# Two-layer mixed-expert feed-forward on one core: order of the first loads, shape of the filler products, place of one weight split and of the last tile's halves

## The diff under test

Six edits. The first tile of x comes in two halves of 512 columns, the second half behind weight piece 0, and pieces 0 and 1 are both queued in front of the conditioning's pack; the splits of x and the waits of `main(0, ...)` follow the halves. ScalarE splits the high part of piece 1 before the first Gelu, and VectorE the low part of piece 3 before the conditioning's softmax. The filler is 11 products 512 columns wide where it was 24 of 128 columns, on a block of ones that GpSimd sets in `weights` (overwritten later by the second tile of x). On TensorE the first two steps of `main(0, 0, 0)` stand in front of `cond(0)`. At the hand-over, ScalarE does `tw_high(2)` in front of the high part of piece `N1 + 6` instead of behind it. In the last tile all of bank 2 and its experts' product come first, then bank 3's eight steps and its product, and the transposition of `hw` stands behind five steps of bank 2 instead of seven.

```diff
--- before.py
+++ after.py
@@ -103,6 +103,7 @@
         part_h, part_l = part[:, 0, 0:BG * ZW], part[:, 1, 0:BG * ZW]
         yh, yl = (part[:, s, :].rearrange("p (k n) -> p k n", k=3) for s in range(2))
         X0 = 3 * J * 2 * BANK0
+        wide = weights[:, X0 - 512:X0]
         xs = weights[:, X0:X0 + 4 * D].rearrange("p (b s j t) -> p b s j t", b=2, s=2, j=J)
         x_hl = [(xs[:, 0, 0], xs[:, 0, 1]), (xs[:, 1, 0], xs[:, 1, 1]),
                 (lhs_h[:, 0], lhs_l[:, 0]), (lhs_h[:, 1], lhs_l[:, 1])]
@@ -199,6 +200,7 @@
         xt_in, xr0_in, xr12_in, bias_ld = pair("xt_in"), pair("xr0_in"), pair("xr12_in"), pair("bias_ld")
         last_in = sem("last_in")
         x_hi, x_lo = sem("x_hi"), sem("x_lo")
+        first_in, first_hi, first_lo = sem("first_in"), sem("first_hi"), sem("first_lo")
         wsum_done, wsum_ready = sem("wsum_done"), sem("wsum_ready")
         biased0, biased12 = sem("biased0"), sem("biased12")
         row_ready0, row_ready12 = sem("row_ready0"), sem("row_ready12")
@@ -232,6 +234,10 @@
         y_done, y_read, stored = sem("y_done"), sem("y_read"), pair("stored")
         last_stored = pair("last_stored")
 
+        def first_x(h):
+
+            return xo[:, 0, 512 * h:512 * h + 512].rearrange("p (j t) -> p j t", j=4)
+
         def later(t, n):
 
             return not isinstance(t, int) or t >= n
@@ -386,10 +392,11 @@
                 src = cond_rows.rearrange("b o -> (b o)")[bass.ts(t, P)]
                 sp.dma_start(bias_in[:, u, :], src.unsqueeze(0).to_broadcast([P, P])).then_inc(bias_ld[u], 16)
 
-            load_xt(0, 0)
+            sp.dma_start(xo[:, 0, 0:512], a["xt"][0:P, 0:512]).then_inc(first_in, 16)
             chunk(0)
+            sp.dma_start(xo[:, 0, 512:D], a["xt"][0:P, 512:D]).then_inc(xt_in[0], 16)
+            chunk(1)
             sp.dma_start(cbuf[:, 0:CPACK], a["cpack"]).then_inc(cond_in, 16)
-            chunk(1)
             load_xt(1, 1)
             chunk(2)
             chunk(3)
@@ -568,6 +575,7 @@
         @block.gpsimd
         def _(pool):
             pool.memset(f32(ones[:, :]), 1.0).then_inc(zeroed, 1)
+            pool.memset(f32(wide), 1.0).then_inc(zeroed, 1)
             pool.memset(eps[:, :], LN_EPS).then_inc(zeroed, 1)
             pool.memset(f32(mix_hl[:, :, :, :]), 0.0).then_inc(zeroed, 1)
             pool.memset(count[:, :], 0.0).then_inc(zeroed, 1)
@@ -705,14 +713,17 @@
                 act.wait_ge(var_ready, t + 1)
                 act.activation(sc[:, 0:1], mv[:, 1:2], ACT.Sqrt, bias=eps[:, 0:1]).then_inc(std_ready, 1)
 
-            act.wait_ge(zeroed, 2)
+            act.wait_ge(zeroed, 3)
             act.activation(sc[:, 7:8], eps[:, :], ACT.Gelu).then_inc(tables, 1)
-            x_high(0, 0, 0)
+            act.wait_ge(first_in, 16)
+            act.activation(x_hl[0][0][:, 0:4, :], first_x(0), ACT.Copy).then_inc(first_hi, 1)
             split_hi(0)
+            act.wait_ge(xt_in[0], 16)
+            act.activation(x_hl[0][0][:, 4:8, :], first_x(1), ACT.Copy).then_inc(x_hi, 1)
+            split_hi(1)
             act.wait_ge(cond_in, 16)
             act.wait_ge(cond_pe, 1)
             act.activation(h1, ps[:, BC[0], 0:B], ACT.Gelu, bias=cb0).then_inc(cond_act, 1)
-            split_hi(1)
             x_high(1, 1, 0)
             act.wait_ge(cond_pe, 2)
             act.activation(h2, ps[:, BC[1], 0:B], ACT.Gelu, bias=cb1).then_inc(cond_act, 1)
@@ -837,12 +848,12 @@
             y_high(TILES - 1, 2)
             split_hi(N1 + 5)
             z_high(1)
-            split_hi(N1 + 6)
 
             def phase_b(t, u, it):
                 if before_end(t, 2):
                     tw_high(t + 2)
                 if at(t, 0):
+                    split_hi(N1 + 6)
                     split_hi(N1 + 7)
                 q_copy(t)
                 soft_exp(t)
@@ -938,16 +949,21 @@
 
             MIX_LINKS, ROUTE_LINKS = 3, 14
             A_LINKS = MIX_LINKS + ROUTE_LINKS
-            x_low(0, 0)
+            dve.wait_ge(first_hi, 1)
+            dve.tensor_tensor(x_hl[0][1][:, 0:4, :], first_x(0), f32(x_hl[0][0][:, 0:4, :]),
+                              ALU.subtract).then_inc(first_lo, 1)
             split_lo(0)
+            dve.wait_ge(x_hi, 1)
+            dve.tensor_tensor(x_hl[0][1][:, 4:8, :], first_x(1), f32(x_hl[0][0][:, 4:8, :]),
+                              ALU.subtract).then_inc(x_lo, 1)
             split_lo(1)
             x_low(1, 1)
             split_lo(2)
+            split_lo(3)
             dve.wait_ge(cond_pe, 3)
             dve.tensor_tensor(lg, ps[0:B, BC[0], 64:64 + KATT], cb2, ALU.add).then_inc(cond_dve, 1)
             dve.wait_ge(cond_dve, 1)
             dve.tensor_reduce(am[:, 0:1], lg, X, ALU.max, negate=True).then_inc(cond_dve, 1)
-            split_lo(3)
             dve.wait_ge(cond_act, 3)
             restart(0)
             link(dve.tensor_reduce(am[:, 1:2], ex, X, ALU.add))
@@ -968,7 +984,7 @@
             x_low(3, 3)
             split_lo(5)
             y_low(1, 0)
-            dve.wait_ge(zeroed, 4)
+            dve.wait_ge(zeroed, 5)
             restart(2)
             mix_matrix(0, 0)
             split_lo(6)
@@ -1210,7 +1226,7 @@
 
 
                 for _ in range(n):
-                    pe.matmul(ps[:, BC[1], 384:512], ones[:, :], ones[:, :], start=True, stop=True,
+                    pe.matmul(ps[:, BC[1], :], ones[:, :], wide, start=True, stop=True,
                               skip_group_check=True)
 
 
@@ -1249,7 +1265,10 @@
 
             def main(t, b, k, j0=0, j1=J):
                 slot = y_slot(t, k)
-                if j0 == 0 and k == 0:
+                if at(t, 0) and j0 == 0 and k == 0:
+                    pe.wait_ge(first_hi, 1)
+                    pe.wait_ge(first_lo, 1)
+                elif k == 0 and (j0 == 0 or at(t, 0) and j0 == 4):
                     pe.wait_ge(x_hi, t + 1)
                     pe.wait_ge(x_lo, t + 1)
                 previous = slot_before(t, k)
@@ -1285,10 +1304,10 @@
                 split_product(ps[:, mix_bank(t, k), 0:BANK0], (mix_hl[:, b, 0, :], mix_hl[:, b, 1, :]),
                               (yh[:, slot, :], yl[:, slot, :])).then_inc(mix_done[k], 1)
 
-            pe.wait_ge(zeroed, 1)
-            keep_warm(24)
+            pe.wait_ge(zeroed, 2)
+            keep_warm(11)
+            main(0, 0, 0, 0, 2)
             cond(0)
-            main(0, 0, 0, 0, 2)
             cond(1)
             main(0, 0, 0, 2, 4)
             column_sums(0, 0, 4)
@@ -1301,7 +1320,7 @@
             cond(4)
             main(2, 2, 0)
             column_sums(1, 0, J)
-            pe.wait_ge(zeroed, 4)
+            pe.wait_ge(zeroed, 5)
             mix(0, 0, 0)
 
             def phase_a(t, b, it):
@@ -1434,15 +1453,19 @@
                     second(t, u, 2, 0, 4)
                 if nxt:
                     conv(t + 1, 1)
-                second(t, u, 2, 4, 7)
+                late = 5 if at(t, TILES - 1) else 7
+                second(t, u, 2, 4, late)
                 pe.wait_ge(hw_ready, t * 2 + 2)
                 pe.transpose(ps[:, BQ[0], 384:512], hw[:, :, :].rearrange("p e r -> p (e r)"),
                              eye[:, :]).then_inc(hw_t, 1)
-                second(t, u, 2, 7, 8)
-                second(t, u, 3, 6 if at(t, 0) else 0, 8)
+                second(t, u, 2, late, 8)
+                if not at(t, TILES - 1):
+                    second(t, u, 3, 6 if at(t, 0) else 0, 8)
                 pe.wait_ge(hw_hi, t + 1)
                 pe.wait_ge(hw_lo, t + 1)
                 for h in range(2):
+                    if at(t, TILES - 1) and h == 1:
+                        second(t, u, 3, 0, 8)
                     q = slice(512 * h, 512 * h + 512)
                     split_product(ps[:, BQ[2 + h], :], (hw_h[:, :], hw_l[:, :]), (lb1_h[:, q], lb1_l[:, q]),
                                   first=False).then_inc(y_done, 1)
```

## The computation

```python
def _L0_cond_ref(x, embedding, W0, b0, W1, b1, W2, b2, weight, bias_k):
    h = gelu(embedding @ W0 + b0); h = gelu(h @ W1 + b1)
    att = softmax(h @ W2 + b2)
    agg_w = einsum('bk,koi->boi', att, weight[..., 0]); agg_b = att @ bias_k
    return einsum('boi,bih->boh', agg_w, x) + agg_b[:, :, None]

def _L0_ffn_ref(x, ...):      # E = 8 experts, top 2, rank 16
    h = relu(layernorm(xf @ gw1.T + gb1)); gates = h @ gw2.T + gb2
    w = top-2 softmax of gates, masked where an expert has more than its capacity of rows
    return xf @ weight.T + lora(xf, lora_A, lora_B, w) / 16

def _L1_cond_ref(x, c, weight, c_weight, bias):   # grouped convolution, 9 taps, 4 groups
    return conv(x, weight) + (c @ c_weight.T)[:, :, None] + bias

def _L1_ffn_ref(x, W, b, Wq, Wk, A, Bm):
    w = softmax over experts of (x Wq . x Wk) / sqrt(32)
    return x @ W.T + b + sum over experts of w * (x A) Bm

x = x + _L0_ffn_ref(_L0_cond_ref(x, cond_128, ...), ...)
x = x + _L1_ffn_ref(_L1_cond_ref(x, cond_128, ..., fside_S_0), ...)
```

## Baseline

| what | value |
|---|---|
| time, median of 3 | 1289.77 us (1289.06 to 1290.28) |
| profiled execution: its own time, span | 1290.04 us, 1288.3 us |
| TensorE matmul busy | 1279.4 us (99%), 7223 instructions |
| VectorE busy | 714.7 us (55%) |
| ScalarE busy | 280.4 us (22%) |
| GpSimd busy | 239.1 us (19%) |
| moved by DMA | 141.55 MB, mean 110 GB/s |
| chain that ended last | TensorE 92%, VectorE 4%, DMA 1%, issue 1% |

### Profiler output for the unedited kernel

One profiled execution on the slowest core, in us unless ns is written; L12 is line 12 of the kernel. 1 busy time (PEld: TensorE's weight loads), 2 busy tenths in 40 slices (PEclk: granted clock), 3 DMA queues, 4 the chain that ended last, 5 costly groups with the idle time before them and its releaser, 6 DMA issues.

```text
span 1288.3 us, 20752 instructions
## 1 busy us (share of the span) xinstructions
PE 1279.4 (99%) x7223; PEld 1193.6 (93%) x7223; DVE 714.7 (55%) x1727; ACT 280.4 (22%) x515; POOL 239.1 (19%) x173
## 2 busy tenths in 40 slices
PE   9999999999999999999999999999999999999998
PEld 8999999999999998989889889988988988988997
DVE  6887877767777776634434444444443444344432
ACT  6323322222322234211111111111111111111110
POOL 2344522232322330001001001001100100100100
PEclk9999999999999999999999999999999999999999
DMA  8245433333333357434223323322422322342310
GB/s 292 91 133 182 147 114 109 120 128 114 118 109 112 104 195 236 121 88 119 72 71 115 91 69 104 104 69 88 119 70 84 113 80 69 106 102 70 91 47 33
DMA packets 83735, 141.55 MB, mean 110 GB/s; under 512 B 6641, under 2 KB 52081, under 8 KB 83697
## 3 DMA queue, kind: packets, MB, share of 16 engines
q1 hardware_dynamic: 83696, 141.06, 36.1%
HBM read 88.59 MB, written 52.45 MB: 109 GB/s over the span
## 4 chain that ended last, share of the span: by engine, by line
PE 92%; DVE 4%; DMA 1%; issue 1%; POOL 0%; ACT 0%; SPq 0%; DVEq 0%; POOLq 0%; ACTq 0%
PE ps L1205 28%; PE ps L1207 27%; PE ps L1206 27%; PE ps L1346 6%; PE ps L1347 2%; DMA staging<-in_w 1%; DMA z<-in_cpack 0%; DVE weights L877 0%; DVE row L910 0%; POOL mixw L581 0%; DVE part L902 0%; DVE mix_hl L887 0%; PE ps L1439 0%; DVE mixs L884 0%; PE ps L1322 0%
## 5 line engine op out<-in xcount | busy, mean ns | idle before, releaser
L1205 PE MATMUL ps<-weights,lhs_h 128*128 128x512 f32 (+2 forms) x1408 | 498.4, 354 | 0.8 <-issue 0.8
L1207 PE MATMUL ps<-weights,lhs_l 128*128 128x512 f32 (+2 forms) x1408 | 490.2, 348 | 0.0
L1206 PE MATMUL ps<-weights,lhs_h 128*128 128x512 f32 (+2 forms) x1408 | 489.1, 347 | 0.0
L1205 PEld LDWEIGHTS ps<-weights,lhs_h 128*128 128x128 f32 x1408 | 264.8, 188 | 23.9 <-issue 1.1
L1207 PEld LDWEIGHTS ps<-weights,lhs_l 128*128 128x128 f32 x1408 | 264.3, 188 | 20.8
L1206 PEld LDWEIGHTS ps<-weights,lhs_h 128*128 128x128 f32 x1408 | 264.7, 188 | 20.1
L645 POOL TENSOR_TENSOR xo<-row,wsum 128x512 f32<-128x512 f32 x60 | 76.8, 1306 | 662.4 <-DMA out_x<-xo 662.4
L1205 PE MATMUL ps<-weights 128*128 128x396 f32 x384 | 133.0, 346 | 0.0
L1206 PE MATMUL ps<-weights 128*128 128x396 f32 x384 | 132.3, 344 | 0.0
L1207 PE MATMUL ps<-weights 128*128 128x396 f32 x384 | 132.2, 344 | 0.0
L1177 DVE TENSOR_TENSOR xo<-ps,xo 128x512 f32<-128x512 f32 x64 | 43.1, 691 | 148.3 <-PE ps L1207 148.2
(11 more groups left out here) (151 smaller groups left out, 1436.0 us busy)
## 6 DMA issues: line engine op xcount, KB each, us to landing
row<-spill SPq DMA_DIRECT2D x30, 576.0 KB, 4.3
xo<-in_xt SPq DMA_DIRECT2D x32, 512.0 KB, 3.8
z<-x_round SPq DMA_DIRECT2D x64, 256.0 KB, 5.3
out_x<-xo SPq DMA_DIRECT2D x31, 512.0 KB, 2.7
x_round<-row SPq DMA_DIRECT2D x60, 256.0 KB, 2.0
row<-in_xr SPq DMA_DIRECT2D x31, 394.0 KB, 3.2
spill<-row SPq DMA_DIRECT2D x31, 394.0 KB, 4.0
staging<-in_w SPq DMA_DIRECT2D x8, 832.0 KB, 6.6
```

Of the source, the lines that this page charges most:

```text
L1205: pe.matmul(out_ap, lhs[0], rhs[0], start=first, stop=False, skip_group_check=True)
L1206: pe.matmul(out_ap, lhs[0], rhs[1], start=False, stop=False, skip_group_check=True)
L1207: return pe.matmul(out_ap, lhs[1], rhs[0], start=False, stop=last, skip_group_check=True)
```

## Timing with the edit

The kernel needs nearly the same time, 0.19% less.

| | before | after |
|---|---|---|
| time, median of 12 runs each | 1289.88 us (1288.87 to 1292.08) | 1287.1 us (1285.29 to 1290.93) |
| ratio, 95% interval | | 0.9981 (0.9973 to 0.9989) |
| span of the profiled execution | 1288.3 us | 1285.1 us |
| TensorE matmul busy | 1279.4 us | 1275.6 us |

The kernel became 2.8 us faster by the medians and 3.2 us by the two spans. The ratio is taken over all runs and is not that of the two medians, which is 0.9978. The block of ones for the wide filler is the last 512 columns of the first layer's weights, so what overwrites it later is the last weight piece of that layer and not the second tile of x. The 12 runs after lie in two clumps: eight from 1285.29 to 1287.22 us and four from 1289.43 to 1290.93 us. The clumps matter for the cause, as the experiments show.

What follows compares the result with a forecast made beforehand. TensorE was taken to bound the kernel, busy 1279.4 of 1288.3 us. Savings of 2.5 (start) + 1.3 (hand-over) + 0.2 (end) = 4.0 us gave 1289.8 - 4.0 = 1285.8 us, range 1283.8 to 1288.2 us.

Steps and rivals of the forecast that it cites:

- both main terms: The two largest savings forecast: 2.5 us at the kernel's start and 1.3 us at the hand-over.
- the 0.2%: Whole kernel: chances given were 0.80 for faster, 0.18 for within 0.2% of the old time, 0.02 for slower.
- The start, forecast 2.5 us: Kernel start: fast products from about 6.6 us, tile 1's first product from 14.28 to about 11.8 us, 2.5 us saved.
- The forecast's worst case: Start: clock low until about 12 us plus new gaps lose about 2 us, giving 1290.3 us; slower had chance 0.02.
- That VectorE's later chain moves along: After the start: VectorE's chain begins from conditioning products on TensorE, so it should move earlier too; no separate size.
- The hand-over, forecast 1.3 us: TensorE's 1.32 us idle for the gates' high part goes, as the 1.59 us weight split moves behind it: 1.3 us saved.
- The end, forecast 0.2 us: Last tile: second add still starts when its product ends; only the first store's traffic clears the last store's way, 0.2 us.

## Afterwards

### Why the prediction was near, and which steps missed

The forecast was 1285.8 us, 4.0 us less, in a range from 1283.8 to 1288.2 us; measured were 1287.1 us, 2.8 us less. The direction was right, and in the traces both main terms came within half a microsecond. For the start that was partly luck, since the forecast had only half of what makes its gain. The change came out smaller than forecast, with a ratio of 0.9981 (0.9973 to 0.9989), just inside the 0.2% that the forecast expected it to pass (by the two medians it is 0.22%).

**The main cause** has two parts, measured as a whole at the start and alone at the hand-over. At the start TensorE runs at its fast level from tile 0's first product on, and tile 1's first product moves from 14.28 to 12.23 us: 2.05 us. At the hand-over from the first layer to the second TensorE no longer waits 1.32 us for the gates' high part; with that edit alone the kernel took 1288.94 us against 1290.39 us of the kernel before in the same series. Of the other edits only the place of the conditioning's pack was tested apart: with the pack back in front of weight piece 1 the clock fell in the trace, tile 1 started at 14.39 us, and the kernel took 1288.07 us against 1290.69 us. The halves of x, VectorE's earlier split of piece 3 and the last tile's order were not run apart.

**The start, forecast 2.5 us, was 2.05 us.** The ground given was that wide filler products bring the fast level early and that TensorE then catches up with its data. The first part held: the products of 396 columns took 0.34 us each from 7.32 us on, against 0.53 us before. But the forecast took the fast level, once reached, as given, and counted the new order only for tile 0's earlier start. That was wrong: with the wide filler alone the fast level was lost again while TensorE waited for its data. The start of tile 1's first product, by filler and by order of the loads and splits:

| | narrow filler | wide filler |
|---|---|---|
| old order | 14.28 us | 14.68 us |
| new order | 15.89 us | 12.23 us |

Each cell is one trace, and the old order with the narrow filler gave 15.05 us in another one, that of the hand-over's edit alone, where the conditioning's pack came 0.44 us later. The 12.23 us stand clear of that spread; of the distance between 14.28 and 15.89 us the traces explain 0.47 us, the wait for the Gelu, and 1.0 us, the column sums that stayed slow for longer. The times say the same: 1290.13 against 1290.39 us with the wide filler alone, and 1290.1 against 1290.39 us for all edits with the narrow filler, the hand-over's included. By these medians neither edit alone gains anything. The wide filler alone raised the clock, but TensorE then idled 1.06 us for weight piece 1, and the granted clock fell back to 0.50. In four of its eleven runs the mean granted clock stayed at 1.000, and these lay at 1287.91 to 1288.65 us. The new order alone keeps the idle stretches short but leaves the products slow, and adds a wait for the Gelu. With four filler products put into the stretch of 1.06 us the clock stayed up in the trace and the wide filler did pay: tile 1 started at 13.23 us, and the median was 1288.49 against 1290.69 us. These 2.2 us are more than the 1.05 us that the trace has at tile 1, and the rest is not explained. The forecast's worst case had a low clock together with new gaps; the true link, that gaps make the clock low, was missing from it.

Two things, each of that size, stand behind the half microsecond that was missed. Tile 0 was forecast to start at 6.6 us and came at 7.07 us, as the high part of weight piece 0 was begun only at 5.04 us and its low part finished at 6.92 us. And TensorE idled 0.47 us for the conditioning's first Gelu in the middle of tile 0, a wait that the forecast named for its worst case and left out of its sum. TensorE therefore did not quite catch up; without either of the two it could have, by this count, which no run tests. Tile 1's low part was ready at 11.73 us, where 11.8 us was forecast, and its product began 0.5 us after that.

**That VectorE's later chain moves along** was nearly right. At 78 us TensorE waited 1.5 us for VectorE where it had waited 0.85 us, and the lead sank from 2.07 to 1.43 us; by the hand-over it was 2.02 us again. Of this execution's start nothing was lost in the end. What stretched the wait was not taken apart. It does not belong to the change as such: with three more filler products the wait was 0.86 us, and TensorE went on at 78.03 instead of 78.18 us, though tile 1 had started later.

**The hand-over, forecast 1.3 us, was 1.2 us** in the trace of the whole change (the lead grows from 2.02 to 3.23 us) and 1.45 us by the medians with that edit alone. From the transposition ahead of it to the experts' product the way was 4.77 us before, 3.30 us in the changed kernel and 3.29 us with that edit alone: 1.5 us less in both. The changed kernel's trace has a wait of 0.36 us for VectorE in front of the transposition that the other two do not have, and that took back 0.3 us. What had held the gates' high part was more than the 1.59 us of the weight split: ScalarE had stood idle in front of that split until 508.58 us, for the transfer of its weight piece, while the transposition had been done since 506.3 us. The weight piece's later split made nothing wait.

**The end, forecast 0.2 us, gave nothing.** The forecast saw that the second addition starts when its product ends, in both kernels, and then credited 0.2 us for the first store's traffic, an estimate that no row bore. From the last product's start to the end of the span it is 3.7 us before and after.

**From 3.2 us in the traces to 2.8 us in the medians.** The forecast summed over one execution and left out that the gain of the start is not had in every run. Eight of the changed kernel's 12 runs lie at 1285.29 to 1287.22 us; their median, 1286.7 us, is the 3.2 us below the kernel before. The other four lie at 1289.43 us and above. Three of them had a mean granted clock of 0.997 or 0.998, which fits a clock that fell again after the filler. By my estimate a mean of 0.997 over 1290 us loses 0.003 x 1290 = 3.9 us, 0.998 loses 2.6 us and 0.999 loses 1.3 us; the clumps' medians, 1286.7 and 1289.8 us, are 3.1 us apart. The fourth had 1.000. As the granted clock reads 1.00 also ahead of its first rise, a rise that came late in that run would fit, but no run of the upper clump was traced. Nor is all spread the clock's: 28 runs of the kernel before went from 1288.69 to 1291.76 us, 26 of them at 1.000. Of the eight, seven had 1.000 and one 0.999. With three more filler products, which shorten the idle time in front of tile 0 from 1.29 to 0.75 us, all six runs lay at or below 1287.81 us, at a granted clock of 1.000. Six runs make that likely, not certain.

The Trainium skill, page "TensorE: Matmul & The Clock Gate", section "What's actually happening", states that the engine has the two levels 1.2 and 2.4 GHz and that the number of slow matmuls at the start of one and the same kernel differs from run to run. The traces here agree that the rise does not come at a fixed product: the same 11 filler products, begun at 1.46 or 1.47 us in four kernels, took 4.32, 4.74, 5.02 and 5.06 us. The clumps of one and the same program, about 3 us apart, would fit it too. The section "HAM oscillation — how this bites in real kernels" of that page describes a kernel that waits for data, loses the clock in the wait and restarts slow. The trace agrees on the fall and on the slow restart, with the granted clock at 0.50 and products of 0.53 us behind an idle stretch of 1.06 us. The waits in the section's kernel are longer, about 3 to 5 us each, and for this kernel the measured 1.06 us is what counts.

### What to carry to other kernels

A filler that raises TensorE's clock is worth only what the data behind it can hold: read how long the engine idles between the filler and the first dense stretch, and shorten or fill that in the same change, since here each of the two edits alone gained nothing by the medians, and both together moved tile 1's first product by 2 us in the trace. Look at the order of work on an engine that is far from busy: ScalarE, busy for 22% of the span, held the longest wait of TensorE in the middle of the kernel, as the urgent step stood behind a split for whose weight piece ScalarE was itself waiting; moving one line gave 1.2 to 1.5 us. Where the clock decides, compare lists of runs with the granted clock of each, not one trace with another, because a single trace shows only one of the courses that the clock took: the filler alone gave 1287.91 us in one run and 1291.99 us in another.

### What the runs showed of the hardware

- 24 filler products of 128 columns kept TensorE busy for 5.38 us and did not bring the fast level: the products of 396 columns behind them took 0.53 us each until past 12 us, in all three traces with this filler. Filler products of 512 columns (11 in 4.32 to 5.06 us, 14 in 5.36 us) did bring it: in all five traces with such a filler the products of 396 columns behind it took 0.34 us each from the second one on.
- After such a filler the granted clock fell from 1.00 to 0.50 behind an idle stretch of 1.06 us, and in another kernel around two of 0.47 and 0.34 us. In the changed kernel's trace idle stretches of 1.29 and 0.47 us left it at 1.00, so the length of one gap alone does not decide it.
- The granted clock is shown as 1.00 in the stretch from 8 to 12 us of the kernel before, though its products take 0.53 us each there. The slow level ahead of the first rise is seen only in the durations; the clock's column shows a fall that comes after a rise.
